# First layer: five scaled heads in flight in eight slots, second half's low parts by GpSimd, denominators by ScalarE, gate chain at other steps

## The edit

`RING` (slots for the high and low parts) goes from 4 to 8, of which four lie in memory that the first layer's key and value weights and the raw weights of the third layer (`raw1`) have left, so that step 4 waits until GpSimd has split `raw1`. `LOOK` goes from 3 to 5, and VectorE's low parts are made four steps ahead of `project`, where it was two. GpSimd makes all low parts of the second half (it made 12 of 16 there, and makes 8 of 16 in the first half, as before). The addition of epsilon that reads the divisors out of PSUM is ScalarE's (`denominators`) instead of VectorE's. The first half's layernorm, gate and update are issued up to 3 steps earlier on each engine. 14 dummy matmuls ahead of `turn_x2(0)` become 4 behind it, and the second half's residual comes behind the first half's second normalisation.

```diff
@@ -38,11 +38,11 @@
 ORDER0 = [(g, j) for j in range(J0) for g in range(G0)]
 PAIRS0 = H0 // 2
 LO_ROW = 16
-LO_BY_POOL = ((0, 1, 0, 1), (0, 1, 1, 1))
+LO_BY_POOL = ((0, 1, 0, 1), (1, 1, 1, 1))
 EXP_RING = 5
-RING = 4
+RING = 8
 AHEAD0 = H0 + 4
-LOOK = 3
+LOOK = 5
 
 NORM_SETS = [(0, (0, 1, 2, 3)), (1, (0, 1)), (1, (2, 3))]
 
@@ -156,7 +156,7 @@
         kvT, ksel = sb("kvT", [KV]), sb("ksel", [G0, J0, 32])
         eq = sb("eq", [EXP_RING, TH])
         den, rn, rn_c, rn_parts = sb("den", [TH]), sb("rn", [TH]), sb("rn_c", [TH], F32R), sb("rn_parts", [len(NORM_SETS), TH], F32R)
-        s_hi, s_lo = sb("s_hi", [RING, TH], F32R), sb("s_lo", [RING, TH], F32R)
+        s_hi, s_lo = sb("s_hi", [RING // 2, TH], F32R), sb("s_lo", [RING // 2, TH], F32R)
         m_hi, m_lo = sb("m_hi", [PAIRS0, 2 * D], F32R), sb("m_lo", [PAIRS0, 2 * D], F32R)
 
 
@@ -170,6 +170,8 @@
             zk, ek = sb("zk", [2, KV], room=room), sb("ek", [2, KV], room=room)
             sk, v0, sk_sum = sb("sk", [NT, KV], room=room), sb("v0", [NT, KV], room=room), sb("sk_sum", [KV], room=room)
             bk, bv = sb("bk", [KV], room=room), sb("bv", [KV], room=room)
+        with ExitStack() as room:
+            s_late = sb("s_late", [2, RING // 2, TH], F32R, room=room)
         raw1 = sb("raw1", [RAW_END])
         wqkv_hi, wqkv_lo = sb("wqkv_hi", [KD, 3 * D], F32R), sb("wqkv_lo", [KD, 3 * D], F32R)
         win_hi, win_lo = sb("win_hi", [KD, W1], F32R), sb("win_lo", [KD, W1], F32R)
@@ -244,6 +246,19 @@
         US = HALVES * H1
 
 
+        def ring_slot(kept, late, i):
+
+            n = i % RING
+            if n < RING // 2:
+                return kept[:, n, :]
+            return s_late[:, late, n - RING // 2, :]
+
+        def hi_slot(i):
+            return ring_slot(s_hi, 0, i)
+
+        def lo_slot(i):
+            return ring_slot(s_lo, 1, i)
+
         def query_home(i):
             return (2, 3, 4, 6, 7)[i % 5] if i < AHEAD0 else (0, 1, 7)[(i - AHEAD0) % 3]
 
@@ -342,7 +357,7 @@
 
                 X, n = divmod(i, H0)
                 pool.wait_ge(s_hi_ready, i + 1)
-                pool.tensor_tensor(s_lo[:, i % RING, :], sq[:, n, half_tokens(X)], s_hi[:, i % RING, :].bitcast(F32), ALU.subtract).then_inc(s_lo_ready[1], 1)
+                pool.tensor_tensor(lo_slot(i), sq[:, n, half_tokens(X)], hi_slot(i).bitcast(F32), ALU.subtract).then_inc(s_lo_ready[1], 1)
 
             def split_weights(i, n0, n1, hi, lo):
                 pool.wait_ge(raw1_in[i], 16)
@@ -386,7 +401,7 @@
             for i in range(HALVES * H0):
                 if lo_by_pool(i):
                     scaled_lo(i)
-                if i == 19:
+                if i == 20:
                     rstd(1, 0, half_tiles(0))
             rstd(2, 0, half_tiles(0))
             rstd(1, 1, half_tiles(1))
@@ -510,7 +525,7 @@
                 cols = slice((n % 2) * D, (n % 2 + 1) * D)
                 for t in range(TPH):
                     tok = slice(t * P, (t + 1) * P)
-                    for m, (lhs, rhs) in enumerate(split_passes(s_hi[:, i % RING, tok], s_lo[:, i % RING, tok], m_hi[:, n // 2, cols], m_lo[:, n // 2, cols])):
+                    for m, (lhs, rhs) in enumerate(split_passes(hi_slot(i)[:, tok], lo_slot(i)[:, tok], m_hi[:, n // 2, cols], m_lo[:, n // 2, cols])):
 
                         mm = pe.matmul(bank_y[X][:, t * D:(t + 1) * D], lhs, rhs, start=n == 0 and m == 0 and t == 0,
                                        stop=n == H0 - 1 and m == 2, skip_group_check=True)
@@ -785,11 +800,10 @@
             query(17)
             query(18)
             output_map(6)
-            factor(0)
             query(19)
-            factor(1)
             output_map(7)
-            factor(2)
+            for i in range(LOOK):
+                factor(i)
             for i in range(HALVES * H0):
                 project(i)
                 if i + LOOK < HALVES * H0:
@@ -802,16 +816,16 @@
                     norm(2, i // 4)
                 if i == 19:
                     turn_x1(0)
-                if i == 21:
+                if i == 20:
                     select(0)
-                if i == 29:
+                if i == 26:
                     turn_hm(0)
-                if i == 30:
+                if i == 27:
                     update(0)
 
 
+            turn_x2(0)
             keep_busy(BUSY, 5)
-            turn_x2(0)
             query_key(0)
             turn_x1(1)
             query_key(1)
@@ -909,6 +923,13 @@
                 act.wait_ge(m_done, p + 1)
                 act.activation(m_hi[:, p, :], bank_a[p % 2][:, :], ACT.Copy).then_inc(m_hi_ready, 1)
 
+            def denominators(n_set):
+
+                act.wait_ge(norm_done, n_set + 1)
+                if n_set:
+                    act.wait_ge(rn_ready, 2 * n_set)
+                act.activation(den[:, :], bank_n[:, 0:TH], ACT.Copy, bias=DEN_EPS).then_inc(den_ready, 1)
+
             def factor_hi(n_set):
 
                 act.wait_ge(rn_ready, 2 * (n_set + 1))
@@ -921,7 +942,9 @@
                 act.wait_ge(scaled, i + 1)
                 if i >= RING:
                     act.wait_ge(y_done, i - RING + 1)
-                act.activation(s_hi[:, i % RING, :], sq[:, n, half_tokens(X)], ACT.Copy).then_inc(s_hi_ready, 1)
+                if i == RING // 2:
+                    act.wait_ge(w1_lo_ready, 2)
+                act.activation(hi_slot(i), sq[:, n, half_tokens(X)], ACT.Copy).then_inc(s_hi_ready, 1)
 
             def x1T_out(X):
                 act.wait_ge(x1T_done, X + 1)
@@ -1058,6 +1081,7 @@
             map_hi(4)
             query_cap(16)
             query_exp(16)
+            denominators(0)
             map_hi(5)
             query_cap(17)
             query_exp(17)
@@ -1068,9 +1092,11 @@
             query_cap(19)
             scaled_hi(0)
             query_exp(19)
+            scaled_hi(1)
             map_hi(7)
-            scaled_hi(1)
             scaled_hi(2)
+            scaled_hi(3)
+            scaled_hi(4)
             for i in range(HALVES * H0):
                 if i + AHEAD0 < HALVES * H0:
                     query_cap(i + AHEAD0)
@@ -1078,8 +1104,12 @@
                     scaled_hi(i + LOOK)
                 if i + AHEAD0 < HALVES * H0:
                     query_exp(i + AHEAD0)
+                if i == 5:
+                    denominators(1)
                 if i == 7:
                     factor_hi(1)
+                if i == 13:
+                    denominators(2)
                 if i == 13:
                     act.wait_ge(q_done, HALVES * H0)
                     act.wait_ge(place_in, 16)
@@ -1090,9 +1120,9 @@
                     x1T_out(0)
                 if i == 20:
                     squares(0)
-                if i == 25:
+                if i == 22:
                     gate_exp(0)
-                if i == 29:
+                if i == 26:
                     hmT_out(0)
             x2T_out(0)
             x1T_out(1)
@@ -1178,11 +1208,8 @@
             def invert(n_set, part):
 
                 tok = slice(part * P, (part + 1) * P)
-                if part == 0:
-                    dve.wait_ge(norm_done, n_set + 1)
-                    if n_set:
-                        dve.wait_ge(parts_ready, n_set)
-                    dve.tensor_scalar(den[:, :], bank_n[:, 0:TH], DEN_EPS, None, ALU.add).then_inc(den_ready, 1)
+                if part == 0 and n_set:
+                    dve.wait_ge(parts_ready, n_set)
                 dve.wait_ge(den_ready, n_set + 1)
                 dve.reciprocal(rn[:, tok], den[:, tok]).then_inc(rn_ready, 1)
 
@@ -1201,7 +1228,7 @@
 
                 X, n = divmod(i, H0)
                 dve.wait_ge(s_hi_ready, i + 1)
-                dve.tensor_tensor(s_lo[:, i % RING, :], sq[:, n, half_tokens(X)], s_hi[:, i % RING, :].bitcast(F32), ALU.subtract).then_inc(s_lo_ready[0], 1)
+                dve.tensor_tensor(lo_slot(i), sq[:, n, half_tokens(X)], hi_slot(i).bitcast(F32), ALU.subtract).then_inc(s_lo_ready[0], 1)
 
             def constant_products():
 
@@ -1464,48 +1491,48 @@
             invert(0, 0)
             invert(0, 1)
             map_lo(5)
+            parts(0)
             query(17)
-            parts(0)
+            scale(0)
             query(18)
-            scale(0)
+            scale(1)
+            scaled_lo(0)
             map_lo(6)
-            scale(1)
+            scale(2)
             query(19)
-            scaled_lo(0)
-            scale(2)
             map_lo(7)
+            scale(3)
+            scaled_lo(2)
+            scale(4)
             for i in range(HALVES * H0):
                 if i + LOOK < HALVES * H0:
                     scale(i + LOOK)
-                if i + 2 < HALVES * H0 and not lo_by_pool(i + 2):
-                    scaled_lo(i + 2)
+                if i + LOOK - 1 < HALVES * H0 and not lo_by_pool(i + LOOK - 1):
+                    scaled_lo(i + LOOK - 1)
                 if i and i + AHEAD0 - 1 < HALVES * H0:
                     query(i + AHEAD0 - 1)
                 if i in (6, 7):
```

(17 more changed lines are left out.)

## The program it belongs to

```
x = layernorm(x + linear_attention(x))    # 16 heads of 128, 4 key heads; this layer is what changes
x = layernorm(x + gated_low_rank(x))      # gate: argmax over 8 experts, of a normalised score
x = layernorm(x + softmax_attention(x))   # 16 heads of 16
x = layernorm(x + expert_ffn(x))          # 8 experts, best 2

# linear attention, per head:
sq = elu(q) + 1;  kv = sk^T v;  k_sum = sum(sk)
attn = (sq @ kv) / (sq @ k_sum + eps)     # the divisor is one number per token and head
out = attn @ Wo.T

# gate:
score = sum((W_n (x - m_n) / |x - m_n|)^2);  gate = sigmoid(slope * (score - center))
sel = argmax(gate);  s = max(gate)
out = (1 - s) * x + s * (bias_sel + degen_sel @ (update_sel @ (x - debias_sel)))
```

## The kernel as it stood

| | us |
|---|---|
| time, median of 3 runs (lowest, highest) | 195.61 (194.75, 195.91) |
| the profiled execution's own time | 194.45 |
| its span, slowest core (spans of the 8 cores) | 192.4 (189.5 to 192.4) |
| TensorE busy | 162.6 (84% of the span) |
| VectorE busy | 126.5 (66%) |
| ScalarE busy | 97.1 (50%) |
| GpSimd busy | 46.5 (24%) |
| TensorE share of the chain that ended last | 57% |

### Its profile

One profiled execution on the slowest core, in us unless ns is written; L12 is line 12 of the kernel. 1 busy time (PEld: TensorE's weight loads), 2 busy tenths in 40 slices (PEclk: granted clock), 3 DMA queues, 4 the chain that ended last, 5 costly groups with the idle time before them and its releaser, 6 DMA issues.

```text
span 192.4 us, 3394 instructions; the slowest of 8 cores (189.5 to 192.4 us)
## 1 busy us (share of the span) xinstructions
PE 162.6 (84%) x1165; PEld 128.6 (67%) x1165; DVE 126.5 (66%) x326; ACT 97.1 (50%) x231; POOL 46.5 (24%) x51
## 2 busy tenths in 40 slices
PE   7869989999959999986976796989899988984770
PEld 5648789987848988775965585756565555553650
DVE  0168992865884668695683838487468997427862
ACT  2049474778675656733422145061378788651220
POOL 1005856797002221336342200021000000101011
PEclk9988999999999999999999998899999999999797
DMA  4999991850000000000000000000000000000001
GB/s 122 264 208 271 344 307 67 255 188 2 0 0 3 0 0 3 0 0 0 5 2 0 0 0 3 0 0 5 1 1 2 7 3 2 7 0 0 0 0 56
DMA packets 5716, 10.24 MB, mean 53 GB/s; under 512 B 1852, under 2 KB 3268, under 8 KB 5572
## 3 DMA queue, kind: packets, MB, share of 16 engines
q1 hardware_dynamic: 5412, 8.99, 16.0%
q10 hardware_dynamic: 288, 1.05, 2.1%
HBM read 9.71 MB, written 0.26 MB: 52 GB/s over the span
## 4 chain that ended last, share of the span: by engine, by line
PE 57%; DVE 21%; ACT 7%; issue 7%; DMA 4%; POOL 2%; SPq 0%; POOLq 0%; DVEq 0%; ACTq 0%
PE bank L454 11%; PE bank L515 8%; PE bank L701 5%; DMA xT<-in_xT 4%; PE bank L647 4%; DVE nmax L1312 3%; PE bank L685 3%; PE bank L730 3%; DVE sk L1158 3%; PE bank L485 2%; PE bank L470 2%; PE bank L437 2%; PE bank L620 2%; PE bank L586 2%; PE bank L672 1%
## 5 line engine op out<-in xcount | busy, mean ns | idle before, releaser
L1312 DVE TENSOR_REDUCE nmax<-bank 128x2 f32<-128x512 f32 x32 | 21.7, 688 | 6.5 <-PE bank L647 6.1
L345 POOL TENSOR_TENSOR s_lo<-sq,s_hi 128x256 fp32r<-128x256 f32 x20 | 15.0, 751 | 41.1 <-ACT s_hi L924 41.1
L357 POOL TENSOR_TENSOR ln_rstd<-ln_mv,half 128x2 f32<-128x2 f32 (+1 forms) x8 | 5.2, 648 | 78.6 <-DVE ln_mv L1235 78.6
L515 PE MATMUL bank<-m_hi,s_lo 128*128 128x256 f32 x64 | 19.5, 305 | 5.0 <-ACT s_hi L924 4.1
L890 ACT ACTIVATE eq<-bank,bq_neg 128x256 f32<-128x256 f32 x32 | 15.1, 473 | 11.2 <-PE bank L454 10.6
L924 ACT ACTIVATE s_hi<-sq 128x256 fp32r<-128x256 f32 x32 | 13.0, 413 | 14.6 <-DVE sq L1198 14.5
L984 ACT ACTIVATE probs<-bank 128x512 f32<-128x512 f32 x32 | 18.3, 595 | 3.1 <-PE bank L672 2.8
L1198 DVE TENSOR_TENSOR sq<-sq,bank 128x256 f32<-128x256 f32 x32 | 12.8, 409 | 10.5 <-PE bank L499 10.4
L454 PE MATMUL bank<-xT_hi,wq_lo 128*128 128x256 f32 x64 | 19.3, 301 | 0.0
L1171 DVE SCALAR_TENSOR_TENSOR sq<-bank,bq,eq 128x256 f32<-128x256 f32 x32 | 15.2, 480 | 5.4 <-ACT eq L894 5.3
L515 PE MATMUL bank<-m_lo,s_hi 128*128 128x256 f32 x64 | 18.0, 282 | 0.0
(11 more groups left out here) (192 smaller groups left out, 403.9 us busy)
## 6 DMA issues: line engine op xcount, KB each, us to landing
sq<-in_wqT SPq DMA_DIRECT2D x4, 512.0 KB, 10.7
wo<-in_woT SPq DMA_DIRECT2D x1, 2048.0 KB, 14.2
raw<-in_wqkv SPq DMA_DIRECT2D x1, 768.0 KB, 6.1
raw<-in_win SPq DMA_DIRECT2D x1, 648.0 KB, 8.7
sq<-in_wkT ACTq DMA_DIRECT2D x1, 512.0 KB, 4.8
xT<-in_xT SPq DMA_DIRECT2D x2, 256.0 KB, 7.8
sq<-in_wvT ACTq DMA_DIRECT2D x1, 512.0 KB, 8.1
x<-in_x SPq DMA_DIRECT2D x1, 512.0 KB, 9.2
```

Source lines behind the costliest of these rows:

```text
L345: pool.tensor_tensor(s_lo[:, i % RING, :], sq[:, n, half_tokens(X)], s_hi[:, i % RING, :].bitcast(F32), ALU.subtract).then_inc(s_lo_ready[ ...
L515: mm = pe.matmul(bank_y[X][:, t * D:(t + 1) * D], lhs, rhs, start=n == 0 and m == 0 and t == 0, stop=n == H0 - 1 and m == 2, skip_group_ch ...
L1312: dve.tensor_reduce(nmax[:, u // 4, :, u % 4], bank_s[u % 2][:, :].rearrange("p (t n) -> p t n", t=TPH), AX.X, ALU.max, negate=True).then_ ...
```

## Timing with the edit

New time over old: 0.963, so faster.

| | before | after |
|---|---|---|
| time, median (lowest, highest), us | 195.18 (193.61, 195.91) | 188.19 (187.11, 192.6) |
| ratio, 95% interval | | 0.963 (0.954 to 0.973) |
| the profiled execution's time / its span, slowest core | 194.45 / 192.4 | 188.65 / 186.9 |

The changed kernel is faster by 7.0 us; by the interval, 5.3 to 8.9 us. The forecast was 192.0 us in a range of 189.5 to 195.0: the way was right, the gain was twice the one that was summed.

What follows compares the result with a forecast made beforehand. The first half's own path, not TensorE, was taken to end the stage. Gains of 1.0, 0.3, 1.3 and at most 1.1 us, less 0.5, were summed to 3.2 to 3.7 us: 192.0 us, range 189.5 to 195.0.

Steps and rivals of the forecast that it cites:

- What bounds the stage: Up to the turn of x2: the first half's own path ends the stage; TensorE is not the bound behind about 80 us.
- More heads in flight "help less": In the stage: more heads in flight help less than TensorE's idle time suggests; the path has to get shorter.
- From the gate product to the turn: First half's gate product to turned x2: 15.1 us counted against 16.2 before, a gain of 1.1 us at most.
- The start: At the start: factors no longer wait 1.1 us for reciprocals, as an addition leaves VectorE; gain 1.0 us.
- The residual: First half's residual on VectorE: it comes behind two reciprocals, which stay, so it gains only 0.3 us more.
- Normalisation and gate product: Behind the first half's residual: normalisation one step earlier, turn and gate product closer behind it; gain 1.3 us.
- The second half's turn: At the second half's turn: the second residual, now later, gives back 0.5 us.
- The way to no gain: VectorE scales no head for over 4 us, factor banks block TensorE, the granted clock falls afterwards; then 196 us.

## Looking back

### Why the prediction was off by half, point by point

The main cause of the 7.0 us: the first half's own path (residual, layernorm, gate, update, layernorm, turn of x2) ends the stage, and it got shorter, because its pieces were issued earlier in every engine's program and because with two more heads in flight they no longer stand behind late heads. From the first projection to the turned x2 (the stage) the cores whose granted clock stayed at 1.00, 2.4 GHz, took 52.05 us before and 47.27 after. On such cores the earlier steps alone, with three heads in flight, gave 1.6 us (50.41), and five heads in flight alone, with the old steps, 2.2 (49.81). Both together, with four low parts of the second half still made by VectorE, gave 4.2 (47.86, on one core), and moving these to GpSimd another 0.6. So the two parts nearly add up. A fall of the clock to 1.2 GHz in the stage takes part of this back: it fell on four of the eight cores in the changed kernel, on one before, and on six with five heads in flight alone, whose median core gained only 0.7 us. Another 1.0 us came ahead of the stage, between the key-value state and the first projection.

Where the stage's time went, us, medians of the cores at 1.00:

| from, to | before | new steps alone | five in flight alone | changed, but three in flight | changed |
|---|---|---|---|---|---|
| first projection, residual | 26.8 | 26.8 | 26.7 | 26.4 | 26.4 |
| residual, normalisation | 4.1 | 4.1 | 3.2 | 4.8 | 2.8 |
| normalisation, start of the gate product | 3.4 | 2.8 | 3.7 | 2.5 | 3.3 |
| the gate product | 1.1 | 1.2 | 1.1 | 1.2 | 1.2 |
| its end, turned x2 read by ScalarE | 16.7 | 15.5 | 15.1 | 15.5 | 13.6 |

- **What bounds the stage: right.** The forecast said that the path and not TensorE's idle time sets the end. In the changed kernel TensorE idles about as much as before (1.9 to 2.1 us of each ten), and with five heads in flight and nothing else it no longer waited for a head, but for the layernorm, the pick and the turned x2.
- **More heads in flight "help less", and no term for them in the stage: wrong, and the step that failed.** The forecast took the path for a thing apart from the heads, and its sum had nothing for the two more heads behind the first projection. With three heads in flight in the changed kernel the stage took 50.4 us instead of 47.3, so they are worth 3.1. With three the path's layernorm stood behind two low parts on GpSimd (merged at 88.3 us, power at 90.6), and the addition of the update behind the scaling of the last heads (input ready at 100.8 us, start at 102.0).
- **From the gate product to the turn, at most 1.1 us forecast: the term that this hit hardest.** The forecast counted 15.1 us where 16.2 had stood. On the slowest core it took 13.0 (89.65 to 102.61 us). For three heads in flight the count was right: from the product's end to the readout of the turned x2 the new steps took 15.5 us against 16.7, 1.2 less. Five heads in flight took it to 13.6, 3.0 less than before. Most of the further 1.9 us lies behind the pick: 0.7 between the hidden values and the update on TensorE, and 1.1 between that and its addition.
- **The start, 1.0 us forecast: right.** From the key-value state to the first projection it went from 26.0 to 25.0 us. Epsilon's addition left VectorE ahead of the reciprocals (the 0.44 us instruction `den` before), and the rest is put down to the order of queries, maps and factors, which was not tried alone.
- **The residual, 0.3 us more: right in size, by another cause.** It came 0.4 us sooner behind the first projection. With four low parts back on VectorE it was 26.7 us again, although epsilon's addition stayed on ScalarE: what left VectorE in front of it was a low part.
- **Normalisation and gate product, 1.3 us forecast: right in size (1.5), and by luck.** Nearly all of it lies between residual and normalisation, 4.1 us before and 2.8 after, where the new steps alone gave nothing (4.1) and five heads in flight alone gave 0.9. What the new steps alone gave of this term is 0.6, between the normalisation and the product. Before, on core 0, the variances were merged at 86.2 us and the power on GpSimd began at 87.4, behind a low part; after, on core 1, merged at 83.0 and begun at 83.1. The lines of GpSimd, before and then after:

```profile
86.53 0.92 POOL L345 TENSOR_TENSOR s_lo<-sq,s_hi 128x256 fp32r<-128x256 f32 x1 [0.97 <-ACT s_hi L924]
87.42 0.89 POOL L357 TENSOR_TENSOR ln_rstd<-ln_mv,half 128x2 f32<-128x2 f32 x1
```

```profile
81.80 0.74 POOL L360 TENSOR_TENSOR s_late<-sq,s_late 128x256 fp32r<-128x256 f32 x1 [0.40 <-ACT s_late L947]
83.10 0.71 POOL L372 TENSOR_TENSOR ln_rstd<-ln_mv,half 128x2 f32<-128x2 f32 x1 [0.56 <-DVE ln_mv L1262]
```

- **The second half's turn, 0.5 us given back: too much.** The second x1 came 3.6 us behind the first x2 before and 3.8 after, so 0.2.
- **The way to no gain did not happen.** VectorE scaled no head for 3.5 us (88.4 to 91.9), not over 4, and no factor or projection waited for that: factors (L514) went on at 90.19, 91.01, 91.84 and 92.67 us. The granted clock did fall: to 0.83 over the stretch from 80 to 90 us on three of eight cores, where it was 1.00 before. These three read the turned x2 at 102.3, 102.6 and 103.3 us, the four cores at 1.00 from 80 to 110 us at 101.4 to 102.0: about 1 us each, small beside the gain.
- **What remains.** Of the 7.0 us, 1.0 and, in the median core, 4.5 lie in the changed part. Another 0.5 us lies ahead of it, in the same code. Behind it the median core took 83.2 us before and 82.7 after; in both kernels three cores took 81.2 to 81.7 us there and five 82.7 to 83.8. The rest is not explained. A sum for the changed part alone could have come to about 190 us.

### What to carry to other kernels

Where one half's long chain of small steps runs beside another half's bulk work on in-order engines, count the chain's length and not the bulk engine's idle time, step by step from the rows; and count it again for every change to the bulk work, because what the chain waits for is mostly bulk work that was written ahead of it in the program. Depth of lookahead and place of the chain both act on that: at full granted clock they gave 2.2 and 1.6 us alone, and 4.8 together with the low parts moved off VectorE. Compare a stage core by core and at the same granted clock: here its length then repeats to 0.1 us, while medians over all cores made the 2.2 us of five heads in flight look like 0.7.

### What the runs showed of the hardware

**What a fall of the granted clock costs.** In the changed kernel one fall to 1.2 GHz within the stage made it 0.6 to 1.2 us longer, with three heads in flight 1.2, with five in flight alone 1.5 to 1.6 for one fall and 3.0 to 3.2 for two (cores at 1.00: 47.3, 50.4 and 49.8 us).

**VectorE's normalisation is twice as long while GpSimd subtracts.** The pair of `xf<-x` instructions (128x256, one input, out of and into SBUF) in the kernel with new steps alone, with GpSimd idle, and in the changed kernel, with GpSimd's `s_late` running from 83.84 to 85.36 us:

```profile
86.77 0.73 DVE L1241 TENSOR_SCALAR xf<-x,ln_mv,ln_rstd 128x256 f32<-128x256 f32 x2 [1.29 <-POOL ln_rstd L357]
```

```profile
83.96 1.55 DVE L1268 TENSOR_SCALAR xf<-x,ln_mv,ln_rstd 128x256 f32<-128x256 f32 x2
```

One took 0.41 us in the first and 0.81 in the second. The Trainium skill's page "SBUF — State Buffer", section "Who interferes with whom", says that a `tensor_scalar` can enter a mode that uses the port pair shared with GpSimd, and that whichever engine comes second waits. By that rule the trace agrees: both of the pair take twice as long, and GpSimd's subtractions stay at 0.7 to 0.8 us. The pair stands in the path of the changed kernel. Before, and with four of the second half's low parts back on VectorE, only the first of the pair was long (0.81 and 0.40 us), so moving these low parts costs 0.4 us here. It costs another 0.5 in the pick, where a short step with two inputs in SBUF falls into a subtraction (changed kernel, core 4; 0.18 with four low parts back):

```profile
92.67 0.65 DVE L1277 TENSOR_TENSOR gt_key<-gt_eq,rank 128x16 f32<-128x16 f32 x1
```

```profile
92.56 0.73 POOL L360 TENSOR_TENSOR s_late<-sq,s_late 128x256 fp32r<-128x256 f32 x1
```

Neither was in the forecast, and moving the low parts still gained 0.6 us net.

**A granted clock that is neither full nor half.** With the old steps and 14 dummies in the changed kernel, and with five heads in flight alone, the stretch from 20 to 30 us, where key, value and query products are dense, ran at 0.81 or 0.82, on all eight cores of both. Core 3 with the old steps and 14 dummies, and the same stretch of the changed kernel's core 1:

```profile
20.00:30.00 10.00, 10.00 (x61) 9.25 (x60) 6.91 (x10) 4.89 (x13) 7.61 (x5) 0.81 0.87 278
```

```profile
20.00:30.00 10.00, 8.70 (x68) 8.06 (x66) 6.68 (x10) 5.33 (x14) 8.87 (x5) 1.00 0.92 294
```

The Trainium skill's page "TensorE: Matmul & The Clock Gate", Part 1, describes a limiter that takes a whole die to 13/16 when three or more of its cores run dense matmuls. The value agrees; but the profiled executions of the kernels before and after, with the same eight cores on the same products, show 1.00 there. From key-value state to first reciprocal it cost about 1.0 us (20.7 us with five in flight alone against 19.7 before, with the same code up to there). The stages compared above start at 54 us or later, behind it.
